# Masking the lag weights and forming the second query-key products on GpSimd, with sums from the sorted lags

**Profile.** How to read it: one execution, slowest core, us unless ns; L and a number is a source line. 1 busy time by engine, 2 the same in 40 slices (tenths; PEclk the granted TensorE clock), 3 DMA queues, 4 the chain that set the end, 5 groups by cost and what they waited for, 6 DMA issues and landing times.

```text
span 197.9 us, 2926 instructions; the slowest of 8 cores (194.9 to 197.9 us)
## 1 busy us (share of the span) xinstructions
PE 168.3 (85%) x1061; PEld 117.2 (59%) x1061; DVE 154.5 (78%) x245; ACT 110.2 (56%) x142; POOL 115.6 (58%) x107
## 2 busy tenths in 40 slices
PE   0837899299999978993199999999999988999994
PEld 0312754247644623441078888888888756889893
DVE  1079999999896599677898596989975899999053
ACT  2123447570464396003487997985595697646560
POOL 1011992069990079998289789987675605078600
PEclk9995898757888885888658888888888888888899
DMA  7899998938804949239619999999999170001122
GB/s 177 202 359 320 333 327 201 336 93 278 237 6 126 330 104 316 81 89 326 222 45 315 305 306 315 310 304 325 298 323 310 36 267 3 0 3 53 31 70 63
DMA packets 8781, 40.29 MB, mean 204 GB/s; under 512 B 1346, under 2 KB 3522, under 8 KB 5056
## 3 DMA queue, kind: packets, MB, share of 16 engines
q1 hardware_dynamic: 8768, 40.11, 64.8%
HBM read 37.49 MB, written 1.05 MB: 195 GB/s over the span
## 4 chain that ended last, share of the span: by engine, by line
PE 64%; DVE 22%; DMA 5%; issue 4%; POOL 2%; ACT 2%; SPq 1%; DVEq 0%; POOLq 0%
PE work L1303 24%; PE work L1347 11%; DVE am L797 6%; PE work L1239 5%; DMA xl<-in_x 5%; PE slots L1165 4%; PE work L1246 4%; PE work L1242 4%; PE work L1230 3%; PE work L1214 2%; DVE region L1095 2%; PE slots L1171 2%; ACT region L737 1%; PE work L1247 1%; DVE region L850 1%
## 5 line engine op out<-in xcount | busy, mean ns | idle before, releaser
L797 DVE TENSOR_REDUCE am<-raw 128x2 f32<-128x2050 f32 (+2 forms) x28 | 67.1, 2395 | 1.3 <-DVE region L850 0.2
L540 POOL TENSOR_SCALAR stage<-raw,rw 128x1024 int8<-128x1024 f32 x43 | 48.4, 1143 | 31.4 <-DVE rw L820 31.1
L624 ACT ACTIVATE wT<-slots 128x2048 bf16<-128x2048 int8 (+1 forms) x22 | 39.6, 1838 | 17.2 <-PE slots L1165 17.2
L1303 PE MATMUL work<-region,wT 128*128 128x256 bf16 (+1 forms) x352 | 48.7, 307 | 0.0
L1303 PEld LDWEIGHTS work<-region,wT 128*128 128x128 bf16 (+1 forms) x352 | 38.5, 110 | 8.1 <-issue 0.6
L1347 PE MATMUL work<-region 128*128 128x128 bf16 x352 | 26.5, 234 | 0.9 <-ACT region L771 0.7
L1183 PE MATMUL work<-region,const 128*128 128x512 f32 x28 | 18.0, 794 | 10.1 <-DMA const<-in_fwd 5.7
L1347 PEld LDWEIGHTS work<-region 128*128 128x128 bf16 x352 | 22.9, 104 | 4.6 <-ACT region L771 1.8
L667 ACT ACTIVATE region<-work 128x512 f32<-128x512 f32 x18 | 10.5, 595 | 18.1 <-PE work L1183 11.1
L544 POOL TENSOR_SCALAR stage<-raw,rw 128x2560 int8<-128x2560 f32 x6 | 14.4, 2398 | 9.6 <-DVE rw L823 8.3
L635 ACT ACTIVATE region<-slots 128x2048 bf16<-128x2048 int8 x8 | 15.0, 1869 | 7.5 <-PE slots L1171 7.5
(11 more groups left out here) (119 smaller groups left out, 240.1 us busy)
## 6 DMA issues: line engine op xcount, KB each, us to landing
raw<-in_wgu SPq DMA_DIRECT2D x21, 1024.0 KB, 7.3
raw<-in_wd SPq DMA_DIRECT2D x6, 1376.0 KB, 8.8
region<-in_wd SPq DMA_DIRECT2D x2, 1376.0 KB, 10.9
region<-in_ctx SPq DMA_DIRECT2D x2, 512.0 KB, 6.3
xl<-in_x SPq DMA_DIRECT2D x2, 512.0 KB, 8.9
region<-region SPq DMA_DIRECT2D x4, 256.0 KB, 4.5
out<-xl SPq DMA_DIRECT2D x7, 128.0 KB, 1.8
region<-in_w_rms SPq DMA_DIRECT2D x1, 512.0 KB, 4.4
```

Of the source, the lines that this page charges most:

```text
L540: pool.tensor_scalar(to[:, g * D:(g + 1) * D], raw_gu(u)[:, g, :], rw[:, u, g:g + 1], QMAX, ALU.mult, ALU.mult).then_inc(rounded_by_pool, 1)
L624: act.activation(wT[:, u % WT_SLOTS].rearrange("p g (b e) n -> p (g b) e n", e=QUAD)[:, 0:blocks], slot_bytes(at, 0, blocks), ACT.Copy).th ...
L797: dve.tensor_reduce(am[:, u, 0:n], src, AX_X, ALU.max, apply_absolute_value=True).then_inc(row_max_done, 1)
L1303: mm = pe.matmul(bank[0:n, g * L:(g + 1) * L], w, qT[:, k, :], start=(k == 0), stop=(k == NK - 1))
```

**Old kernel.**

| | before |
|---|---|
| time, median of 2 runs | 199.93 us (199.87 to 199.99) |
| the profiled execution | 199.7 us, span of its slowest core 197.9 us |
| busy share of the span | PE 85%, VectorE 78%, ScalarE 56%, GpSimd 58% |
| granted TensorE clock, mean of each core | 0.805 to 0.842 |
| attention, 38.5 to 66.0 us of the span | PE busy 27.44 of 27.5 us, VectorE 22.83, GpSimd 18.08 |
| attention, 66.0 to 90.4 us | PE busy 22.47 of 24.4 us, VectorE 19.82, GpSimd 19.94 |
| feed-forward, 100 to 125 us | PE busy 25.00 of 25 us, VectorE 20.42, GpSimd 22.41, DMA share 0.87 |
| feed-forward, 125 to 155 us | PE busy 30.00 of 30 us, VectorE 24.14, GpSimd 22.55, DMA share 0.92 |

**Task.**

```python
topk = int(C * np.log(L))                       # 11
corr = jnp.fft.ifft(qf * jnp.conj(kf), axis=2).real
w, idx = jax.lax.top_k(corr.transpose(0, 1, 3, 2), topk)
w = jax.nn.softmax(w, axis=-1)
for i in range(topk):
    g = jnp.minimum(idx[:, :, None, :, i] + pos, L - 1)
    out = out + w[:, :, None, :, i] * jnp.take_along_axis(v, g, axis=2)
...
x = x + jnp.tanh(g_xattn[0]) * attention(_layernorm(x), ctx, ctx)
# feed-forward: q, s = round(rmsnorm(layernorm(x))); Wgq, Wuq, Wdq rounded by rows
h = jax.nn.silu(gate) * up
out = jnp.einsum('ti,di->td', q2, Wdq) * s2 * wsd.T
x = x + jnp.tanh(g_ffn[0]) * out
```

**Modification.** GpSimd takes over `keep`: for each head it makes a 0/1 mask from R and multiplies the weights by it, where VectorE did both in one instruction and summed at the same time. The softmax sums now come from the 11 largest values alone (`tops`): their exponents are taken by ScalarE and summed by VectorE while the last lags are still being marked, so the weights are normalised before they are masked. The second half's query-key products go from VectorE, which read the queries from PSUM, to GpSimd, for which ScalarE first copies the queries to SBUF. TensorE transposes the weights head by head as they are masked, and makes the correlations of the second half before unit 3's transposes rather than behind them. Ten units are ready ahead of the feed-forward matmuls in place of twelve, and the places of `weights(...)` and of some loads move.

```diff
@@ -119,7 +119,7 @@
 
 Q_AFTER = 10
-READY = 12
+READY = 10
 RMS_LOAD = 9
 TRANSPOSED = []
 for _u in range(UNITS):
@@ -165,8 +165,8 @@
 
-SCALED = [17, 19, 20, 22, 23, 24, 25, 26, 26, 26, 26]
-TRANSPOSED_BY = [14, 16, 17, 19, 20, 21, 22, 23, 23, 23, 24]
+SCALED = [15, 17, 19, 20, 22, 23, 24, 25, 26, 26, 26]
+TRANSPOSED_BY = [12, 14, 15, 17, 18, 20, 21, 22, 23, 23, 24]
 
 HALVED, HALF_AT = NI + 4, 9
@@ -207,8 +207,9 @@
         minus_half = sb("minus_half", [P, 2])
         bn = sb("bn", [P, 2, NT, 2, 6])
         cols = sb("cols", [P, 64])
-        M1 = sb("M1", [P, HEADS, 8])
-        M2 = sb("M2", [P, HEADS, 8])
+        M = sb("M", [P, HEADS, 16])
+        M1, M2 = M[:, :, 0:8], M[:, :, 8:16]
+        tops = sb("tops", [P, HEADS, TOPK])
         nmax = sb("nmax", [P, HEADS])
         Z = sb("Z", [P, HEADS])
         rz = sb("rz", [P, HEADS])
...
@@ -502,13 +508,15 @@
             load(4)
             swap_keys()
             swap_held(0)
-            for u in range(5, RMS_LOAD):
-                load(u)
+            load(5)
+            load(6)
             swap_held(1)
             for n, name in enumerate(("g_x", "g_f")):
                 sp.dma_start(gates[:, n:n + 1], io[name].partition_broadcast(P)).then_inc(gate_in, 16)
-
-            sp.wait_ge(mask_done, 2 * HEADS)
+            for u in range(7, RMS_LOAD):
+                load(u)
+
+            sp.wait_ge(kept_done, 2 * HEADS)
             sp.dma_start(w_rms, io["w_rms"].partition_broadcast(P)).then_inc(rms_in, 16)
             for u in range(RMS_LOAD, UNITS):
                 load(u)
@@ -559,6 +567,28 @@
                     pool.tensor_tensor(dst[:, 0, :], src[:, 0, :], src[:, 1, :], ALU.add).then_inc(fold_done[1], 1)
                     pool.tensor_tensor(dst[:, 1, :], src[:, 0, :], src[:, 1, :], ALU.subtract).then_inc(fold_done[1], 1)
 
+            def second_products():
+
+                full(pool, "corr", 0, 0)
+                for i in range(2):
+                    wait_emptied(pool, "k", 1, i)
+                for i in range(2):
+                    wait_emptied(pool, "q", 1, i)
+                pool.tensor_tensor(PT[:, 0], qn, KS[1][:, 0], ALU.mult).then_inc(second_products_done, 1)
+                pool.wait_ge(k_swapped, 32)
+                for i in (1, 0):
+                    pool.tensor_tensor(PT[:, 1, i], qn[:, i], KS[1][:, 1, i], ALU.mult).then_inc(second_products_done, 1)
+
+            def keep(h):
+
+                for n in range(HEADS):
+                    at = HEADS * h + n + 1
+                    pool.wait_ge(taken16_done, at)
+                    pool.tensor_scalar(R[:, n, :], R[:, n, :], -1.0e38, 1.0, ALU.is_lt, ALU.mult).then_inc(mask_done, 1)
+                    pool.wait_ge(mask_done, at)
+                    pool.wait_ge(weights_done, at)
+                    pool.tensor_tensor(W[:, n, :], W[:, n, :], R[:, n, :], ALU.mult).then_inc(kept_done, 1)
+
             def key_products(h):
 
                 for i in range(2):
@@ -582,10 +612,15 @@
             pool.tensor_tensor(rstd, veps, minus_half[:, :], ALU.pow).then_inc(rstd_done, 1)
             weights(1)
             fold_second()
-            weights(5)
+            weights(3)
+            keep(0)
+            second_products()
+            weights(4)
             key_products(0)
             held_products(0)
-            weights(9)
+            weights(5)
+            keep(1)
+            weights(7)
             key_products(1)
             held_products(1)
             weights(READY)
@@ -679,6 +714,11 @@
                 for i in range(2):
                     empty(US[h][:, 0, i, :], "u", h, i)
 
+            def second_queries():
+
+                for i in (1, 0):
+                    empty(qn[:, i, :], "q", 1, i)
+
             def odd(h):
                 if h == 1:
                     act.wait_ge(corr_done, 2)
@@ -691,6 +731,10 @@
                     full(act, "wt", 0, 1)
                 for n in range(HEADS):
                     act.activation(W[:, n, :], CR[:, n, :], ACT.Exp, bias=nmax[:, n:n + 1]).then_inc(exp_done, 1)
+
+            def top_exponents(h):
+                act.wait_ge(shifted_done, h + 1)
+                act.activation(tops[:, :, :], tops[:, :, :], ACT.Exp).then_inc(top_exps_done, 1)
 
             def normalise_weights(h):
                 act.wait_ge(inverse_sum_done, h + 1)
@@ -715,19 +759,22 @@
             keys(1)
             held(0)
             exponents(0)
-            weights(2)
+            top_exponents(0)
+            second_queries()
             normalise_weights(0)
             held(1)
             weight_spectra(0, 0)
+            weights(2)
+            weight_spectra(0, 1)
             weights(3)
-            weight_spectra(0, 1)
             odd(1)
             weights(4)
-            exponents(1)
-            weights(5)
             act.wait_ge(gate_in, 32)
             act.activation(tanhs[:, :], gates[:, :], ACT.Tanh).then_inc(gate_done, 1)
+            exponents(1)
+            top_exponents(1)
             normalise_weights(1)
+            weights(5)
             weight_spectra(1, 0)
             weight_spectra(1, 1)
             weights(Q_AFTER)
@@ -852,23 +899,6 @@
                 for i in range(2):
                     dve.sem_inc(freed("q", 0, i), 1)
 
-            def second_products():
-
-
-                full(dve, "corr", 0, 0)
-                for i in range(2):
-                    full(dve, "q", 1, i)
-                b = work_use("q", 1, 0)[0]
-                queries = work[:, b:b + 2, :]
-                for i in range(2):
-                    wait_emptied(dve, "k", 1, i)
-                dve.tensor_tensor(PT[:, 0], queries, KS[1][:, 0], ALU.mult).then_inc(products_done, 1)
-                dve.wait_ge(k_swapped, 32)
-                dve.tensor_tensor(PT[:, 1], queries, KS[1][:, 1], ALU.mult).then_inc(products_done, 1)
-                dve.wait_ge(products_done, 6)
-                for i in range(2):
-                    dve.sem_inc(freed("q", 1, i), 1)
-
             def correlations(h):
                 even = heads(full(dve, "corr", h, 0))
                 wait_emptied(dve, "corr", h, 1)
@@ -882,7 +912,7 @@
             def largest(h):
 
                 if h == 1:
-                    dve.wait_ge(mask_done, HEADS)
+                    dve.wait_ge(kept_done, HEADS)
                 for n in range(HEADS):
                     dve.max(M1[:, n, :], CR[:, n, :]).then_inc(top8_done, 1)
                 for n in range(HEADS):
@@ -895,21 +925,15 @@
                     dve.max(M2[:, n, :], R[:, n, :]).then_inc(top16_done, 1)
                 dve.wait_ge(top16_done, HEADS * (h + 1))
 
+                dve.tensor_tensor(tops[:, :, :], M[:, :, 0:TOPK], M[:, :, 0:1].broadcast_to([P, HEADS, TOPK]),
+                                  ALU.subtract).then_inc(shifted_done, 1)
                 link(dve.memset(M2[:, :, TOPK - 8:8], TAKEN), pad_done, h + 1)
                 for n in range(HEADS):
                     dve.match_replace(R[:, n, :], M2[:, n, :], R[:, n, :], TAKEN).then_inc(taken16_done, 1)
-
-            def keep(h):
-
-                for n in range(HEADS):
-                    dve.wait_ge(taken16_done, HEADS * h + n + 1)
-                    dve.wait_ge(exp_done, HEADS * h + n + 1)
-                    dve.scalar_tensor_tensor(out=W[:, n, :], in0=R[:, n, :], scalar=-1.0e38, in1=W[:, n, :],
-                                             op0=ALU.is_lt, op1=ALU.mult, accum_out=Z[:, n:n + 1]).then_inc(mask_done, 1)
-                dve.wait_ge(mask_done, HEADS * (h + 1))
-                if h == 1:
-                    dve.wait_ge(weights_done, HEADS)
-                dve.reciprocal(rz[:, :], Z[:, :]).then_inc(inverse_sum_done, 1)
+                    if n == 1:
+                        dve.wait_ge(top_exps_done, h + 1)
+                        link(dve.tensor_reduce(Z[:, :], tops[:, :, :], AX_X, ALU.add), sum_done, h + 1)
+                        dve.reciprocal(rz[:, :], Z[:, :]).then_inc(inverse_sum_done, 1)
 
             def weighted(h):
 
@@ -962,14 +986,12 @@
             weights(3)
             correlations(0)
             largest(0)
-            keep(0)
-            second_products()
             weights(7)
             weighted(0)
             correlations(1)
             largest(1)
-            keep(1)
             residual(0, 0)
+            weights(8)
             residual(0, 1)
             weights(9)
             weighted(1)
@@ -1197,7 +1219,7 @@
                     spectrum("q", C_FWD, qf, h, (0,))
                 else:
                     pe.wait_ge(fold_done[h], 4)
-                    spectrum("q", C_FWD, qf, h)
+                    spectrum("q", C_FWD, qf, h, (1, 0))
 
             def held(h):
 
@@ -1207,7 +1229,10 @@
             def correlations(h):
                 for eo in (1, 0):
 
-                    pe.wait_ge(products_done, 6 if h else 2 if eo else 4)
+                    if h == 0:
+                        pe.wait_ge(products_done, 2 if eo else 4)
+                    else:
```

(30 more changed lines are left out.)

**After the run.** Change in run time: +1.7%.

The change made the kernel slower: 203.31 us as the median of 11 runs (202.41 to 206.07) against 200.15 us of 10 runs before, a ratio of 1.0169 with a 95% interval of 1.0134 to 1.0204. That is clear of the noise, but the interval does not tell whether it is more or less than 2%. In the profiled execution two cores of one die had a granted clock near 0.91; its slowest core, which is read here, had 0.80, as the slowest core before had.

The account below looks back on a forecast made before the run. TensorE was taken to bound the kernel almost throughout from 38.5 us; gains of 1.3 and about 3 us plus two moved transposes, less spectra waits, end attention 4 us earlier. Most should reach the end: 196.3 us, range 193.8 to 199.5.

Parts of the forecast that it names:

- The price of a mask: First half on GpSimd: a mask about 0.3 us per head, with its 0.74 us multiply some 4.2 us for four heads.
- Four microseconds off attention: The attention part should end 4 us earlier, from TensorE starting earlier and having its gaps closed.
- The release of the banks: First half: ScalarE instead of VectorE frees the banks, ending TensorE's 4.25 us idle; transposes end near 39.2, not 40.5: 1.3 us.
- the gap of unit transposes ahead of the second half's aggregation matmuls: Second half, 71.62 to 75.25 us: about 3 us of TensorE gaps go, and two units' transposes of 0.5 us each leave.
- the spectra for ScalarE's copies: Counted against the gain: spectra directly follow the transposes and wait for ScalarE's bank copies, about 0.7 us a half.
- Both still fit, barely.: Beside feed-forward matmuls: two fewer ready units add about 4.5 us to GpSimd, 4.8 to VectorE; most gain still reaches the end.
- The rival: Feed-forward: added work does not fit, TensorE waits for weights, whole gain lost, about 201 us; no chance of its own given.

**Why the prediction was wrong.**

The prediction was 196.3 us, 3.6 us below the 199.93 us known then, from an attention part 4 us shorter; measured were 203.31 us, 3.2 us more than the 200.15 us of the kernel before beside it.

**The main cause.** With two fewer weight units (of about 1 MB) prepared ahead of them, the feed-forward's gate and up matmuls, here the gate and up stage, took 3.5 us longer (56.2 against 52.7 us on the slowest core). That was thought nearly free. And the shorter attention that was to pay for everything did not come, because GpSimd makes a mask in 1.07 us and not in 0.3. Runs on a second chip, where the kernel before took 192.85 us at a higher TensorE clock, take the two apart. The kernel before with ten units ready in place of twelve, and nothing else, was 1.8% slower (interval 1.3 to 2.3%). The whole change with the masks alone moved back to VectorE was 0.5% slower (0.1 to 0.9%), so with ten units in both, the rest of the change gained 2.3 us (194.35 against 196.69 us). With twelve units in both, moving the masks from GpSimd to VectorE took the kernel from 203.54 to 200.83 us. On a third chip, where the kernel before took 194.06 us, the whole change was 2.8% slower (2.3 to 3.2%).

**The price of a mask.** The step that failed first is "a mask of about 0.3 us, a quarter of its 1143 ns rounding": it took the time of a rounding of 1024 values and scaled it to 256. A mask measured 1.07 us, the eight 8.6 of the 19.2 us that GpSimd got; masking a half took 7.9 us from the first mask to the last multiply, and not some 4.2. The multiply was right (0.73 us against 0.74). The first half's transposes ended at 42.05 us where 39.2 was forecast. The Trainium skill, "GPSIMD Engine Reference", section "4.1 Engine selection", says that one-input work is roughly at line rate on GpSimd and two-input work about half as fast as on VectorE. For this mask the trace disagrees: one input of 256 values took 1069 ns, more than the 727 ns of a two-input multiply of the same size; on VectorE the eight masks took 0.46 us each on average.

**Four microseconds off attention.** They did not come: attention ended at 90.55 us after and 90.40 before. The release of the banks was moved off VectorE as predicted, and the gap of unit transposes ahead of the second half's aggregation matmuls did shrink. But the weight transposes now wait for GpSimd and the spectra for ScalarE's copies (1.40 us in the second half, where about 0.7 was counted), and the aggregation started at 76.63 us in place of 75.25. On the second chip, with twelve units ready in both kernels, attention ended at 87.9 us with the masks on GpSimd and at 83.1 us with them on VectorE (means of eight cores): the masks alone cost 4.8 us there.

**"Both still fit, barely."** The step that the two units' work fits beside the gate and up matmuls missed too. Read from the trace of the slowest core, the 3.5 us are 1.0 us of first matmuls at 1.2 GHz, 1.05 us for two units' transposes that now lie in a full stage, about 0.3 us of a unit's transposes at the lower clock, and 1.0 us of waiting for weights; 3.3 in sum. The forecast counted the two units here as work for GpSimd and VectorE only. Their transposes it took off the attention part without adding them to this stage, and the clock that they had kept up as filler in a wait of TensorE stood in no term. On the two other chips the stage took 50.2 to 50.6 us with twelve units ready (three kernels) and 53.6 to 54.2 us with ten (three, without the one of the next paragraph), as means of eight cores.

A run shows the clock's part at its place: on the third chip, eight unread transposes ahead of the stage took its first 16 matmuls from 3.44 to 1.91 us on the slowest core, and the granted clock of 100 to 106 us from 0.53 to 0.84. This agrees with the Trainium skill, "TensorE: Matmul & The Clock Gate", section "What's actually happening", that the array's clock is throttled by default until activity releases it. That run also left out half the bytes of four units; it gained 2.1 us in all, which it does not divide between the two.

**The rival.** It was that the units do not fit: "the supply of weights stands where it stood, TensorE catches up with it and waits", to about 201 us. The direction was right, the mechanism only in small part. On the first chip the wait was at most 1.0 us on the six cores with the lower clock and nothing on three of them, whose stage grew all the same. On the third chip TensorE waited 3.7 to 4.8 us in the stage before the change and 4.0 to 5.0 us after. The waiting was not a matter of bytes either: without 2.1 MB of loads TensorE waited 4.33 us (4.18 with them). Twelve units could not simply be put back: with them the whole change was 5.4% slower on the second chip, because VectorE waited 8.17 us for a slot that GpSimd freed late.

What stays open: on the first chip no run separates masks from ten units; there the trace alone puts the difference into the gate and up stage. The products on GpSimd, the sums from the sorted lags and the new order were never run apart from each other.

**What to carry to other kernels.**

Price an operation on another engine by a row of that operation on that engine, not by scaling another one: a mask of 256 values, a comparison and a multiply, cost GpSimd nearly as much as a rounding of 1024. An engine that paces a ring of buffers has less room than its busy share says, since work given to it moves every later release, and so every later load. Before taking filler work out of a wait of TensorE, look at what follows: here the filler was free there, cost its full time in the next stage (1.05 us), and without it that stage's first 16 matmuls took 3.57 us in place of 2.58. Before blaming a wait on a change, look for it in the kernel before on the same chip: on the third chip it was there, and nearly as long.

**What the runs showed of the hardware.**

- GpSimd's less-than-and-multiply with immediate values took 1069 ns for 128x256 values in float32, and multiply-and-multiply to int8 took 1148 ns for 128x1024. VectorE did the first in 0.46 us on average, once in 0.26 us.
- Chips differ: the kernel before took 200.15 us on the first (granted clocks of its cores 0.805 to 0.842), 192.85 us on the second and 194.06 us on the third (0.885 to 0.923 in its profiled execution there). On the slowest core the clock in the dense part of the gate and up stage was 0.81 on the first and 1.00 on the third.
- TensorE's waits for weights go with its clock. Before the change no core of the first chip waited in that stage, and every core of the third waited 3.7 to 4.8 us. In the profiled execution after the change on the first chip, the two cores at 0.90 to 0.91 waited 4.3 and 5.0 us, and the six at 0.80 to 0.81 at most 1.0 us.
- With eight more transposes ahead of the stage the granted clock of 100 to 106 us was 0.84 in place of 0.53 on the slowest core, and the stage's first 16 matmuls took less than 2.1 us on six of eight cores, against 3.28 us or more on all eight without.
